# Cross-attention output projection computed as three products of rounded halves, with two shared buffers and another opening order

## The edit

`Wo` and `OT` (the cross-attention output) become pairs of `float32r` halves, and `pe_XO` makes three products with them. ScalarE writes the high half of each head pair's output; a new VectorE instruction, `ot_lo`, takes the low half out of the same bank, once in every section. `Wo` is loaded into the buffer `rows`, and is split at the first `ot`, the high half by ScalarE and then the low half by VectorE, while ScalarE waits. The buffer `tn` goes: `x` is normalised in place in `xt`, and the second normalisation is written into `O2`; `O2T` shares `affine_T`. The load of the next `x` moves to behind the transposes. In the opening, the projections of `k` come ahead of `q1` to `q3`, the first scores come earlier, and the statistics of batch 1 come behind `k3`.

```diff
         Wqs, Wks, Wvs = (pair(n, [P, KD, H * HD]) for n in ("Wq", "Wk", "Wv"))
-        Wos = sa("Wo", [P, HT, D])
+        Wos = pair("Wo", [P, HT, D])
         swos = sa("swo", [P, KD, D])
...
         cT = ZC[:, 4:6, :], ZC[:, 6:8, :]
-        OT = sa("OT", [P, HT, S])
+        OT = pair("OT", [P, HT, S])
         q_parts, k_parts = pair("q_parts", [P, KD, S]), pair("k_parts", [P, KD, S])
...
         tf = sa("affine_T", [P, KD, S])
-        O2T = sa("O2T", [P, KD, S])
-        xt, ct, tn, xb = (sa(n, [P, TT, D]) for n in ("xt", "ct", "tn", "xb"))
+        O2T = tf
+        xt, ct, xb = (sa(n, [P, TT, D]) for n in ("xt", "ct", "xb"))
+        n1 = O2
         four = sa("rows", [P, 4 * TT, D])
+        Wo_f = four[:, :, :]
         z, zk, xk, n2 = (four[:, TT * k:TT * k + TT, :] for k in range(4))
...
         oy_out = sem("oy_out")
-        ot_ready = sem("ot_ready")
+        ot_hi, ot_ready = sem("ot_hi"), sem("ot_ready")
+        wo_hi, wo_lo = sem("wo_hi"), sem("wo_lo")
         bq_scaled = sem("bq_scaled")
...
         dbank = {job: n % 2 for n, (job, _) in enumerate(DENSE)}
-        HEAD = ("T0", "T1", "q0", "k0", "q2", "q1", "v10", "k1", "k2", "q3", "v00", "k3")
+        HEAD = ("T0", "T1", "q0", "k0", "k1", "k2", "k3", "v10", "q1", "q2", "q3", "v00")
         D_USE = [Uses(DENSE[k::2], [job for job in HEAD if dbank[job] == k]) for k in range(2)]
...
                 pe.wait_ge(ld_c, (b + 1) * 16)
-            pe_transpose_in(pe, (tn, ct)[n], dense(job)).then_inc(dense_full[dbank[job]], 1)
+            pe_transpose_in(pe, (xt, ct)[n], dense(job)).then_inc(dense_full[dbank[job]], 1)
...
                 if first(i):
-                    pe.wait_ge(ld_self, 80)
+                    pe.wait_ge(wo_lo, 1)
             if q == 0 and half == 1:
...
             for t in range(half * HT // 2, (half + 1) * HT // 2):
-                last = pe.matmul(bank(dense("XOm"))[:, q, :], OT[:, t, q * P:(q + 1) * P], Wos[:, t, :],
-                                 start=t == 0, stop=t == HT - 1)
+                last = three(pe, bank(dense("XOm"))[:, q, :], OT, Wos, lambda m: m[:, t, q * P:(q + 1) * P],
+                             lambda m: m[:, t, :], t == 0, t == HT - 1)
             if q == TT - 1 and half == 1:
...
             pe.wait_ge(ln_done["n1"], i)
-            pe_transpose_in(pe, tn, dense("P2T")).then_inc(dense_full[dbank["P2T"]], 1)
+            pe_transpose_in(pe, n1, dense("P2T")).then_inc(dense_full[dbank["P2T"]], 1)
...
             for t in range(HT):
-                pe.matmul(Op[1][:, 0:D], bvc[:, t:t + 1].to_broadcast([P, P]), Wos[:, t, :],
+                pe.matmul(Op[1][:, 0:D], bvc[:, t:t + 1].to_broadcast([P, P]), Wo_f[:, t, :],
                           start=t == 0, stop=t == HT - 1)
...
             pe_qk(pe, -1, "k", 0)
-            pe_qk(pe, -1, "q", 2)
             pe_X1(pe, -1, 0)
-            pe_qk(pe, -1, "q", 1)
-            pe_v(pe, -1, 1, 0)
-            pe_X1(pe, -1, 1)
             pe_qk(pe, -1, "k", 1)
             pe_qk(pe, -1, "k", 2)
+            pe_X1(pe, -1, 1)
+            pe_qk(pe, -1, "k", 3)
+            pe_v(pe, -1, 1, 0)
+            pe_qk(pe, -1, "q", 1)
+            pe_qk(pe, -1, "q", 2)
             pe_qk(pe, -1, "q", 3)
             pe_v(pe, -1, 0, 0)
-            pe_qk(pe, -1, "k", 3)
...
                 act.wait_ge(x2_av, (i * GX + p) * 2 + 2)
-                act.activation(OT[:, p, :], Op[0][:, 0:S], ACT.Copy).then_inc(ot_ready, 1)
+                if first(i) and p == 0:
+                    act.wait_ge(ld_self, 80)
+                    act.activation(Wos[0][:, :, :], Wo_f, ACT.Copy).then_inc(wo_hi, 1)
+                    act.wait_ge(wo_lo, 1)
+                act.activation(OT[0][:, p, :], Op[0][:, 0:S], ACT.Copy).then_inc(ot_hi, 1)
...
             q(-1, 0)
+            x_exp(-1, 0)
+            x_exp(-1, 1)
+            v(-1, 1, 0)
+            q(-1, 1)
             q(-1, 2)
-            x_exp(-1, 0)
-            q(-1, 1)
-            v(-1, 1, 0)
-            x_exp(-1, 1)
             act.wait_ge(ld_small, 16 * SMALL)
...
                 if has(b):
-                    ln_apply("x", xt, tn, b)
+                    ln_apply("x", xt, xt, b)
...
                 if has(b):
-                    ln_apply("n1", z, tn, b)
+                    ln_apply("n1", z, n1, b)
...
                     dve.tensor_copy(PT[:, s, :], Sp[s][:, :]).then_inc(scoresT_free[s], 1)
+
+            def ot_lo(i, p):
+                if not has(i):
+                    return
+                if first(i) and p == 0:
+                    dve.wait_ge(wo_hi, 1)
+                    dve.tensor_tensor(Wos[1][:, :, :], Wo_f, f32(Wos[0][:, :, :]), ALU.subtract).then_inc(wo_lo, 1)
+                dve.wait_ge(ot_hi, i * GX + p + 1)
+                dve.tensor_tensor(OT[1][:, p, :], Op[0][:, 0:S], f32(OT[0][:, p, :]), ALU.subtract).then_inc(ot_ready, 1)
...
             x_max(-1, 0)
+            k(-1, 1)
             x_rec(-1, 0)
+            k(-1, 2)
             x_max(-1, 1)
-            k(-1, 1)
+            k(-1, 3)
+            x_rec(-1, 1)
             lnx_stats(1)
-            x_rec(-1, 1)
             lnx_apply(1)
-            k(-1, 2)
             dve.wait_ge(ld_small, 16 * SMALL)
...
                .then_inc(spare_ready, 1)
-            k(-1, 3)
...
                 x_rec(i, 2)
+                ot_lo(i, 0)
                 ln1_stats(i - 1)
...
                 x_rec(i, 3)
+                ot_lo(i, 1)
                 y_out_T(i, 0)
...
                 x_rec(i, 4)
+                ot_lo(i, 2)
                 P2_lo(i, "P2q")
...
                 x_rec(i, 1)
+                ot_lo(i, 7)
                 y_max(i, 3)
...
+            norm_p(-1, 0)
             rsqrt("x", 1)
-            norm_p(-1, 0)
             norm_p(-1, 1)
...
                     .then_inc(ld_qkb, 16)
-            sp.wait_ge(ln_done["x"], 1)
+            sp.wait_ge(*is_full("T0", -1))
             load_x(1)
...
                     load_c(i + 2)
+                    if has(i):
+                        sp.wait_ge(*is_full("T0", i))
+                        load_x(i + 2)
                 store_qk(i, 0)
...
                     load_r(i)
-                if has(i + 3):
-                    sp.wait_ge(ln_done["x"], i + 3)
-                    load_x(i + 3)
                 place_qk(i, 2)
```

More of the change, by code:

```diff
@@ L1445, in body @@
                 x_rec(i, 5)
+                ot_lo(i, 3)
                 y_out_T(i, 1)
@@ L1453, in body @@
                 x_rec(i, 6)
+                ot_lo(i, 4)
                 y_max(i, 0)
@@ L1462, in body @@
                 x_rec(i, 7)
+                ot_lo(i, 5)
                 y_out_T(i, 2)
@@ L1471, in body @@
                 x_rec(i, 0)
+                ot_lo(i, 6)
                 y_out_T(i, 3)
@@ L1841, in _ @@
             assert count[0] == SMALL, count[0]
+            for dst, src in ((Wo_f[:, :, :], Wo.rearrange("h d n -> (h d) n")), (swos[:, :, :], swo),
+                             *((m[:, :, :].bitcast(F32), w) for (m, _), w in zip(sw_parts, (swq, swk, swv)))):
+                sp.dma_start(dst, by_row(src)).then_inc(ld_self, 16)
             sp.wait_ge(pool_rest, 1)
@@ L1846, in _ @@
             sp.dma_start(out[T:T + SPARE, :].rearrange("(t p) d -> p t d", p=P), O2[:, :, :]).then_inc(spare_zeroed, 16)
-            for dst, src in ((Wos[:, :, :], Wo.rearrange("h d n -> (h d) n")), (swos[:, :, :], swo),
-                             *((m[:, :, :].bitcast(F32), w) for (m, _), w in zip(sw_parts, (swq, swk, swv)))):
-                sp.dma_start(dst, by_row(src)).then_inc(ld_self, 16)
             def place_shifts(i, half):
```

## The program it belongs to

```python
def _L0_xattn_ref(inputs_q, inputs_kv, Wq, bq, Wk, bk, Wv, bv, Wo, bo):      # H, HD = 16, 64
    q = jnp.einsum('bqm,mhd->bqhd', inputs_q, Wq) + bq
    k = jnp.einsum('bkm,mhd->bkhd', inputs_kv, Wk) + bk
    v = jnp.einsum('bkm,mhd->bkhd', inputs_kv, Wv) + bv
    attn = jax.nn.softmax(jnp.einsum('bqhd,bkhd->bhqk', q / sqrt(HD), k), axis=-1)
    out = jnp.einsum('bhqk,bkhd->bqhd', attn, v)
    return jnp.einsum('bqhd,hdm->bqm', out, Wo) + bo

x = x + _L0_xattn_ref(_layernorm(x), ctx_1024, ...)
x = x + _L0_ffn_ref(_layernorm(x), ...)
# _L0_ffn_ref: layer norm, self attention (16 heads of 16), layer norm,
# and a mixture of 8 experts with the top 2 of each row
```

## Baseline

| what | value |
|---|---|
| time, median of three | 1703.29 us |
| time of the profiled execution | 1704.28 us |
| its span | 1702.5 us |
| TensorE matmul busy | 1565.5 us, 92% |
| VectorE / ScalarE / GpSimd busy | 60% / 54% / 56% |
| 600 to 675 us: TensorE / VectorE / ScalarE busy | 73.71 / 52.12 / 42.47 us |
| 0 to 46 us: TensorE busy | 27.04 us |
| opening: TensorE idle before the projection at 37.78 us | 3.52 us, until VectorE wrote `KT` |
| `float32r` products after that idle time (40.71 us on) | 0.43 us from start to start for 128x512, against 0.23 us later in the loop |
| split of one 128x2048 weight: ScalarE high half, VectorE low half | 1.92 us, 2.29 us |

### Profiler output for the unedited kernel

How to read it: one execution, slowest core, us unless ns; L and a number is a source line. 1 busy time by engine, 2 the same in 40 slices (tenths; PEclk the granted TensorE clock), 3 DMA queues, 4 the chain that set the end, 5 groups by cost and what they waited for, 6 DMA issues and landing times.

```text
span 1702.5 us, 37091 instructions
## 1 busy us (share of the span) xinstructions
PE 1565.5 (92%) x12199; PEld 1268.9 (75%) x12199; DVE 1019.0 (60%) x2380; ACT 922.0 (54%) x2425; POOL 950.8 (56%) x1018
## 2 busy tenths in 40 slices
PE   5999999999999999999999999988661999999996
PEld 4777777777777777777777777755431999999996
DVE  4455667667676676767667676666434555555542
ACT  3554656556565555656556565553221666666652
POOL 3464545565556555565565556554113678777764
PEclk9999999999999999999999999997655999999998
DMA  4202212123121222212123121222204344444332
GB/s 117 72 16 91 85 42 88 47 73 104 39 83 41 87 71 72 83 41 87 49 69 108 41 73 36 82 79 54 88 26 132 88 97 97 104 99 97 49 45 26
DMA packets 131874, 122.45 MB, mean 72 GB/s; under 512 B 32833, under 2 KB 122817, under 8 KB 131777
## 3 DMA queue, kind: packets, MB, share of 16 engines
q1 hardware_dynamic: 115392, 104.33, 20.3%
q0 software_dynamic: 16384, 16.86, 6.2%
HBM read 69.89 MB, written 42.60 MB: 66 GB/s over the span
## 4 chain that ended last, share of the span: by engine, by line
PE 79%; DVE 8%; issue 4%; ACT 3%; DMA 2%; POOL 1%; SPq 1%; DVEq 0%; ACTq 0%; POOLq 0%
PE dense L357 10%; PE dense L358 8%; PE dense L359 8%; PE dense L566 7%; PE scores L441 6%; PE attn_out L522 5%; PE scoresT L485 4%; PE attn_out L540 3%; PE scoresT L502 3%; DVE self_neg_max L1231 3%; PE attn_out L358 3%; PE attn_out L357 3%; PE attn_out L359 3%; PE scores L460 2%; ACT P_rows L912 2%
## 5 line engine op out<-in xcount | busy, mean ns | idle before, releaser
L1699 POOL TENSOR_SCALAR P_rows<-P_rows,rcx 128x256 f32<-128x256 f32 x512 | 467.4, 929 | 239.9 <-DVE rcx L1239 239.3
L912 ACT ACTIVATE P_rows<-scores,neg_max 128x256 f32<-128x256 f32 x512 | 235.4, 472 | 94.2 <-DVE neg_max L1223 94.2
L1223 DVE TENSOR_REDUCE neg_max<-scores 128x2 f32<-128x512 f32 x256 | 164.8, 686 | 106.7 <-PE scores L441 106.5
L1231 DVE TENSOR_REDUCE self_neg_max<-scores 128x2 f32<-128x512 f32 x256 | 164.1, 683 | 75.6 <-PE scores L460 75.3
L936 ACT ACTIVATE PT<-scoresT 128x512 f32<-128x512 f32 x256 | 138.9, 598 | 53.7 <-PE scoresT L502 52.4
L1570 DVE TENSOR_TENSOR Hl<-hid,Hh 128x512 fp32r<-128x512 f32 x128 | 85.9, 692 | 136.7 <-ACT Hh L1099 136.7
L921 ACT ACTIVATE PT<-scoresT 128x512 f32<-128x512 f32 x128 | 76.8, 600 | 158.6 <-PE scoresT L485 158.6
L1768 POOL DMA_INDIRECT out_rows<-ys,idx x64 | 114.2, 1785 | 48.7 <-DVE ys L1586 30.5
L441 PE MATMUL scores<-KT,QT 64*128 64x256 f32 x1024 | 137.1, 385 | 3.5 <-DVE self_neg_max L1231 1.4
L522 PE MATMUL attn_out<-PT,Vx 128*64 128x256 f32 x1024 | 139.6, 394 | 0.0
L485 PE MATMUL scoresT<-ident,P_rows 128*128 128x128 f32 x1024 | 137.6, 278 | 0.2
(11 more groups left out here) (266 smaller groups left out, 4492.2 us busy)
## 6 DMA issues: line engine op xcount, KB each, us to landing
self_q<-self_q_rows SPq DMA_DIRECT2D x128, 96.0 KB, 2.6
self_k<-self_k_rows SPq DMA_DIRECT2D x128, 96.0 KB, 2.5
self_q_rows<-q_parts_hi SPq DMA_DIRECT2D x64, 128.0 KB
self_k_rows<-k_parts_hi SPq DMA_DIRECT2D x64, 128.0 KB
w1s<-in_L_ffn_w SPq DMA_DIRECT2D x8, 1024.0 KB, 5.3
w2s<-in_L_ffn_w SPq DMA_DIRECT2D x8, 1024.0 KB, 7.9
xt<-in_x SPq DMA_DIRECT2D x16, 256.0 KB, 3.7
ct<-in_ctx SPq DMA_DIRECT2D x16, 256.0 KB, 2.7
```

Source lines behind the costliest of these rows:

```text
L912: last = act.activation(PN[:, r, s, q, :], bank(Sn[s])[:, q, :], ACT.Exp, bias=nm[:, q, h:h + 1], accum_out=den[:, r, 2 * s + q:2 * s + q ...
L1223: dve.tensor_reduce(nm[:, :, 2 * t + s], bank(Sn[s]), AX_X, ALU.max, negate=True)\
L1231: dve.tensor_reduce(nmy[:, :, HT * (t // 4) + 4 * s + t % 4], bank(Sn[s]), AX_X, ALU.max, negate=True).then_inc(scores_free[s], 1)
L1699: last = pool.tensor_scalar(PN[:, t % 2, s, q, :], PN[:, t % 2, s, q, :], rcx[:, t % 2, 2 * s + q:2 * s + q + 1], None, ALU.mult)
```

## Forecast, written ahead of the run

TensorE was taken to set the loop's pace, busy for 73.71 of 75 us. The sum was 1703.3 - 15 (products) + 17 (VectorE delays) - 2 (opening) = 1703.3 us, with a range of 1687 to 1713.

## Measured

Run time went up by 1.0%.

The kernel after takes 1721.05 us, the median of four runs (1719.39 to 1722.87), against 1702.87 us for the kernel before on the same chip, the median of four. The ratio is 1.0103, with a 95% interval of 1.009 to 1.0117: the change made the kernel 18 us slower. The profiled execution has a span of 1720.4 us, against 1702.5 us.

What follows compares the result with a forecast made beforehand.

Steps and rivals of the forecast that it cites:

- rounded products saving 15 us: Output projection on TensorE: 32 plain instructions, 6.9 us, become 48 rounded products, 5.75 us; saves 0.9 us a batch over 16 batches.
- two delays by VectorE giving 17 us back: Loop: first and third low halves each delay work TensorE waits for by 0.6 us, in 14 iterations.
- the opening saving 2 us: Opening: 3.52 us idle and some 2.5 us slow products go, against ScalarE's 1.92 + 2.29 us for splitting Wo; -2 us net.
- the two places where it already waited for VectorE: In each full iteration, TensorE's waits for the self-attention maxima and for the transposed probabilities.
- the strongest way to slower: Low halves in other sections, with little VectorE slack before the maxima, open a third 0.6 us wait: 1711 us; slower overall 0.35.
- The size of one delay: First low half waits for ScalarE's copy, ending 683.05, not 682.81: 0.24 + 0.4, about 0.65 us; third delays maxima likewise.
- the order of the opening saving some 6 us: Opening: the 3.52 us idle goes, with some 2.5 us of slow products behind it.
- the split of the weight taking 4: Opening: ScalarE holds up its queue for the split of Wo, 1.92 + 2.29 us; TensorE waits for transposed inputs behind it.

## Looking back

### Why the prediction was wrong

The forecast was no change, 1703 us (range 1687 to 1713), out of three terms: rounded products saving 15 us, two delays by VectorE giving 17 us back, and the opening saving 2 us. Measured are 1721.05 us, 18 us slower.

**The main cause.** An iteration of the loop does one batch in eight sections, one for each pair of heads. In each section VectorE's fixed order of work got a new instruction, which takes the low half of the output. It waits for ScalarE's high half, and stands ahead of the maxima and copies on which TensorE waits. With that instruction left out, and every product of TensorE kept, the kernel took 1690.89 us in place of 1721.05 us. With all of its work kept, but seven of the eight placed behind VectorE's copy of the transposed probabilities in the next section, it took 1689.42 us. So neither the three products nor VectorE's added work as such slow the kernel; the place of the instruction does, and it costs about 30 us.

**The saving of the products was right.** I put it at 0.9 us a batch, 15 us in all. An iteration takes 72.80 us before the change and 71.97 us with the three products but no low half: 0.83 us less, 13 us over 16 batches. TensorE's rounded products start 0.12 us apart, as read from the other projections.

**The step that failed: "two delays of 0.6 us in 14 iterations give back 17 us".** I had the low halves delay TensorE at the two places where it already waited for VectorE. The mechanism was right: a low half delays work of VectorE for which TensorE waits. Both places were right, too. Over 150 to 1100 us their waits are 16.1 us longer than without low halves: 7.3 us before the transpose of the maxima and 8.8 us before the self-attention products. In the iteration that was followed the second grew from 0.31 to 0.94 us, and the first from 0.82 to 1.34 us. What failed is that only these two were counted. The low halves cost 2.20 us an iteration, not 1.2. The sum lacked a third place, the transposes of the self-attention output, where TensorE had not waited at all and now lost 8.9 us, 0.66 us in that iteration. It also lacked a fourth, the cross-attention scores, with 2.6 us. I had named a third wait, before maxima, as the strongest way to slower, and took it for less likely than not; even its 1711 us lie 10 us below what was measured. A list of waits shows only where the slack is already below zero. At the third place it was small and not shown: VectorE ended its copy at 634.82 us, and TensorE began on it at 635.12 us, 0.30 us later. The low half then delayed that copy by 1.00 us.

**The size of one delay.** I worked it out at the first section, where VectorE comes free just 0.2 us before ScalarE's copy ends, and took the low half of the third section, ahead of the maxima, to act in the same way. But there VectorE stood still for 0.76 us before the low half, which took another 0.34 us, since ScalarE has other work ahead of its copy. That is 1.10 us, not 0.65. The wait before the maxima grew by only 0.52 us, since the next instruction of VectorE had waited 0.48 us for ScalarE before the change, and no longer did. So that my 0.6 us came out there was luck. In the eight sections of the iteration VectorE's idle times before the low half are 0.20, 0.76, 0.76, 0.76, 0.52, 0.16, 0 and 1.00 us. With the instruction cut to one column, and the wait kept, the kernel took 1713.38 us: this makes up 1.46 of the 2.20 us of an iteration.

The Trainium skill has two statements that bear on this. Its page "TensorE: Matmul & The Clock Gate", section "Architectural detail: the array is 16× 32×32, not 1× 128×128", has VectorE and ScalarE as strict first-in, first-out queues. The trace agrees: the instructions behind the waiting one stood still with it, and moving it back in the queue gave 1721.05 - 1689.42 = 31.6 us. "VectorE: DVE Perf Modes", section "The TRN2 errata — SBUF-src ops pay a fixed extra latency per instruction", gives (N + 151)/0.96 ns for an addition of two float32 operands, checked there at 512 and 2048 columns. For 256 columns that makes 424 ns, an estimate by that page's formula; the profile has a mean of 423 ns for the low half, which is a subtraction, with one operand in PSUM.

**The opening.** I forecast -2 us, as the order of the opening saving some 6 us and the split of the weight taking 4. With the plain product, and the new order and the shared buffers kept, the kernel took 1695.2 us against 1701.97 us: the order saves 7 us, and the loop is as before (72.79 us an iteration). The split takes about 6 us, not 4: TensorE is idle for 3.62 us behind it, and then works at a granted clock of 0.50 for some us, which I had counted behind the 3.52 us of idle time that the new order takes away, but not behind this one. The net is about -1 us. The sum was close, as both parts were put 1 to 2 us too low.

The terms as measured are -13 (products), +30 (low halves), -7 (order of the opening), +6 (split): +16 us, against 18 us timed. By the timed medians alone the steps are -7 us (from before to the plain product with the rest of the change), -4 us (three products and the split) and +30 us (low halves), which makes +19 us against the 1701.97 us of that chip. So products and split together are known to some 3 us only.

### What to carry to other kernels

Before an instruction that waits for another engine is put into an in-order queue, look at what stands behind it: its wait can be charged to everything there, however short its work. Put it behind what the bounding engine needs next, and give its producer time; here this alone turned 18 us lost into 12 us gained (1689.42 us). When sizing such a change, add up the slack at every hand-over to the bounding engine within the delay, not only at those in the list of waits: the third place (8.9 us) cost as much as each of the two that were listed (7.3 and 8.8 us).

### What was not expected of the hardware

The opening differs between kernels that have the same work there, and by more than the net effect of the change on it. All began the first projection between 13.5 and 14.8 us, with rounded products 0.21 us apart. They came to 0.12 us apart at 17.53 us in one kernel (the plain product), at 18.40 us in another (no low half), and only at 27.76 us in the kernel after; the others came to it between 25 and 27 us. The granted clock is shown as 1.00 for the whole of it, by the view of windows (stretch, its length, busy us of PE, PEld, DVE, ACT and POOL with their instructions, granted clock, DMA share, GB/s). The kernel after:

```profile
0.00:20.00 20.00, 6.18 (x26) 5.54 (x27) 9.80 (x12) 8.72 (x8) 8.74 (x24) 1.00 0.72 210
20.00:30.00 10.00, 8.94 (x48) 7.51 (x47) 3.98 (x9) 1.93 (x8) 1.22 (x2) 1.00 0.75 211
```

The kernel with no low half:

```profile
20.00:30.00 10.00, 8.94 (x66) 7.78 (x66) 7.05 (x16) 4.40 (x17) 3.66 (x4) 1.00 0.76 213
```

The same 8.94 us of busy time hold 48 products in one and 66 in the other. That the spacing shows the clock is a reading, as the profile gives 1.00 here. It rests on a stretch of the kernel before, 38 to 43 us, where the granted clock is 0.50 and the products with 256 columns stand 0.21 us apart too:

```profile
38.00:43.00 5.00, 5.00 (x18) 4.16 (x18) 0.00 (x0) 0.84 (x2) 5.00 (x6) 0.50 0.62 175
```

256 columns in 0.213 us are 1.2 a ns, the lower level of 1.2 GHz; 0.12 us goes with the level of 2.4 GHz. What TensorE did before the rise was the same up to 0.99 us of idle time behind its first twelve rounded products. Behind that idle time the kernel with no low half was fast, and the kernel after ran 25 more rounded products and eight of the first scores at the slow spacing.

By the Trainium skill, "TensorE: Matmul & The Clock Gate", section "What's actually happening", the moment at which the clock rises varies between runs of one kernel, by 500 ns either way. The traces agree that it varies, but not on the size: the kernel with no low half and the kernel after have the same instructions up to there, and came to it 9.4 us apart (18.40 and 27.76 us). These are single executions of two kernels; why one rose so late stays open.

With the start of the work, 13.63 us against 14.77 us, this makes 4.6 us between two spans: the first product with the values began at 44.60 us with the plain product and at 49.23 us in the kernel after, with the same work up to there. The lengths of iterations within the loop are free of it, and were used above for that reason.
